# Preparing the queries in seven parts, in the same block as the first keys of a cross attention

**Profiler page.** How to read it: one execution, slowest core, us unless ns; L and a number is a source line. 1 busy time by engine, 2 the same in 40 slices (tenths; PEclk the granted TensorE clock), 3 DMA queues, 4 the chain that set the end, 5 groups by cost and what they waited for, 6 DMA issues and landing times. The chain is left out here.

```text
span 1505.0 us, 65303 instructions
## 1 busy us (share of the span) xinstructions
PE 1374.8 (91%) x29999; PEld 927.9 (62%) x29999; DVE 856.4 (57%) x1328; ACT 713.9 (47%) x1049; POOL 502.0 (33%) x665
## 2 busy tenths in 40 slices
PE   1556999999999999999999999999999867999868
PEld 1511576666667667676766666767666655457427
DVE  5332666676766666766666676766666405511421
ACT  1221466656656666665666666656665421210013
POOL 0013344444544444445444444544443104000000
PEclk9775999999999999999999999999999977999989
DMA  5012333333333333333433433333322029000441
GB/s 104 0 30 58 79 67 79 88 66 65 67 79 71 67 83 83 66 65 70 80 67 71 90 73 65 65 78 73 68 67 59 3 81 248 25 1 0 120 116 50
DMA packets 250353, 104.86 MB, mean 70 GB/s; under 512 B 210208, under 2 KB 241760, under 8 KB 250080
## 3 DMA queue, kind: packets, MB, share of 16 engines
q1 hardware_dynamic: 247242, 98.52, 29.6%
q10 hardware_dynamic: 2838, 2.16, 0.5%
HBM read 95.73 MB, written 4.91 MB: 67 GB/s over the span
## 5 line engine op out<-in xcount | busy, mean ns | idle before, releaser
L712 ACT ACTIVATE a_pt<-score 128x896 f32<-128x896 f32 x384 | 352.3, 918 | 249.9 <-PE score L612 128.3
L612 PE MATMUL score<-a_q_max,a_kT 32*128 32x112 f32 x6144 | 441.0, 281 | 5.1 <-ACT a_pt L712 5.0
L593 PE MATMUL wide<-a_kT,a_q_cur 32*112 32x512 f32 (+1 forms) x1536 | 420.4, 623 | 14.8 <-DVE a_kT L862 7.6
L873 DVE TENSOR_REDUCE a_m_part<-wide 112x2 f32<-112x1024 f32 x256 | 312.6, 1221 | 180.9 <-PE wide L593 176.9
L612 PEld LDWEIGHTS score<-a_q_max,a_kT 32*128 32x128 f32 x6144 | 372.9, 186 | 6.9 <-ACT a_pt L712 6.9
L785 POOL TENSOR_TENSOR a_sq<-kc 128x512 f32<-128x512 f32 x192 | 216.8, 1129 | 446.0 <-ACT kc L726 373.4
L667 PE MATMUL acc<-a_pt,a_v 128*32 128x56 f32 x12288 | 233.2, 216 | 1.5 <-issue 1.4
L593 PEld LDWEIGHTS wide<-a_kT,a_q_cur 32*112 32x112 f32 x1536 | 105.7, 171 | 188.4 <-issue 157.5
L556 PE MATMUL key<-a_yT,wk 128*32 128x512 f32 (+1 forms) x1536 | 203.6, 600 | 16.6 <-DVE a_yT L907 9.7
L875 DVE TENSOR_REDUCE a_m_part<-wide 112x2 f32<-112x920 f32 x128 | 142.6, 1114 | 123.2 <-PE wide L602 123.2
L667 PEld LDWEIGHTS acc<-a_pt,a_v 128*32 128x32 f32 x12288 | 175.1, 110 | 45.6 <-issue 2.2
(11 more groups left out here) (234 smaller groups left out, 1607.3 us busy)
## 6 DMA issues: line engine op xcount, KB each, us to landing
a_r_wide<-a_r_rows SPq DMA_DIRECT2D x256, 175.8 KB
y<-in_ctx_dram SPq DMA_DIRECT2D x128, 184.0 KB
w_up<-in_Wg_dram SPq DMA_DIRECT2D x12, 352.0 KB
w_up<-in_Wu_dram SPq DMA_DIRECT2D x12, 352.0 KB
w_down<-in_Wd_dram SPq DMA_DIRECT2D x12, 352.0 KB
a_r_rows<-a_r SPq DMA_DIRECT2D x96, 23.2 KB, 2.0
y<-in_ctx_dram SPq DMA_DIRECT2D x128, 1.5 KB
y<-in_ctx_dram SPq DMA_DIRECT2D x128, 2.0 KB
```

Source lines behind the costliest of these rows:

```text
L593: m = pe.matmul(ps[0:PR, j % 2, 0:w], q_cur[n.par][r, g, :], kT[n.par][g][r, c * BANK:c * BANK + w], start=True, stop=True)
L612: m = pe.matmul(score[:, j % 2, k * PR:(k + 1) * PR], kT[it.par][g][r, t * 128:(t + 1) * 128], q_max[g][r, 0, :], start=True, stop=(t < KT ...
L712: act.activation(pt[e % 2][:].rearrange("p j k q -> p j (k q)"), score[:, :, 0:4 * PR], ACT.Exp).then_inc(probs_done, 1)
L873: ins = dve.tensor_reduce(m_part[g][0:PR, pairs, c], ps[0:PR], AX.X, ALU.max)
```

**Old kernel.**

- time, median of 3 runs: 1508.6 us (1500.91 to 1510.85)
- the profiled execution's own time: 1506.87 us
- its span: 1505.0 us
- TensorE matmuls (PE): 1374.8 us, 91%
- VectorE (DVE): 856.4 us, 57%
- ScalarE (ACT): 713.9 us, 47%
- GpSimd (POOL): 502.0 us, 33%
- mean granted TensorE clock: 0.958 of full speed

**Reference program.**

```python
x = x + xattn(layernorm(x), ctx)              # x (32, 56, 256), ctx (32, 1500, 128)
x = x + ffn(layernorm(x))

def xattn(x, y):                              # 16 heads of 16
    y_main, y_dca = y[:, :-16], y[:, -16:]
    q = _ln((x @ Wq + bq).reshape(b, s1, H, HD), qn_w, qn_b)      # normalised by head
    k, v = _ln(y_main @ Wk + bk, kn_w, kn_b), y_main @ Wv + bv
    k_dca, v_dca = ...                        # the same for y_dca, with its own weights
    return (_attn(q, k, v) + _attn(q, k_dca, v_dca)) @ Wo + bo
```

**Modification.** The query block is gone. Its work is cut into seven parts of two tiles (256 tokens) and moves into the attention's block, in ten steps that take the place of iterations -3 and -2. Step s holds one key unit of the first two sequences and, each for another part: T (transpose of part s), M0 and M1 (last product of part s-3), P (projection of part s-1) and B (second transpose of part s-2). These units go around four PSUM banks, those of `score` and of one `wide` buffer, which the attention uses later; x lies in the buffer of the attention's output, the normalised and squared parts in the value buffers and in a key buffer, the query weights in a probability buffer. The mean and variance of x come from bn_stats and bn_aggr on VectorE, and the input loads are issued by two engines' queues: weights of the keys and the first context by SyncE, x in three pieces and the query weights by ScalarE. GpSimd multiplies the queries by their rstd, and it takes most of the memsets; the memsets of the value buffers come after the ten steps. `key_weights`, `place_value_bias` and `query_weights` do the same work on the weights as before.

```diff
--- before.py
+++ after.py
@@ program
             shared = AttentionShared(env, part)
-            project_queries(env, shared)
             attention(env, shared)
-def project_queries(env, sh):
...
+class QueryParts:
+    N = NT // 2
+    STEPS = N + 3
+    W = 2 * D
+    BANKS = 4
+    def __init__(self, env, sh, v, kT, pt, score, wide, sb):
+        self.score, self.wide = score, wide
+        self.x = env.ctxT[:].rearrange("p g t -> p (g t)")[:, 0:NT * D].rearrange("p (n d) -> p n d", d=D)
+        v0, v1 = (t[:].rearrange("p t c -> p (t c)") for t in v)
+        w = self.W
+        self.pairs = [v0[:, w * p:w * p + w] for p in range(6)] + [v1[:, 0:w]]
+        self.squares = [v1[:, w * p:w * p + w] for p in range(1, 6)] + [kT[1][0][:, w * k:w * k + w] for k in range(2)]
+        weights = pt[1][:].rearrange("p j k q -> p (j k q)")
+        self.wq = weights[:, 0:2 * D].rearrange("p (c h d) -> p c h d", c=2, d=HD)
+        self.bq = weights[:, 2 * D:3 * D].rearrange("p (h d) -> p h d", d=HD)
+        self.means = weights[:, 3 * D:3 * D + 3 * H].rearrange("p (k h) -> p k h", h=H)
+        self.wk_in = [kT[0][0][:, 0:D], kT[0][0][:, D:2 * D]]
+        self.wkT = kT[0][0][:, 2 * D:4 * D]
+        self.xnT = sh.qt[:, G:2 * G]
...
+        self.units = []
+        for s in range(self.STEPS):
+            for name, p in (("T", s), ("M0", s - 3), ("M1", s - 3), ("P", s - 1), ("B", s - 2)):
+                if 0 <= p < self.N:
+                    self.units.append((name, p))
+    def has(self, p):
+        return 0 <= p < self.N
...
+    def ps(self, bank):
+        return (self.score if bank < 2 else self.wide)[:, bank % 2]
...
         acc = ctx.enter_context(nc.psum_tensor("acc", [128, BANK], F32))
+        qp = QueryParts(env, sh, v, kT, pt, score, wide[1], sb)
...
+        X_LOADS = ((0, 4), (4, 9), (9, NT))
...
+        FIRST_KEYS = ((-3, 0, 0), (-3, 0, 1), (-3, 0, 2), (-3, 1, 0), (-2, 1, 1), (-2, 1, 2),
+                      (-2, 0, 0), (-2, 0, 1), (-2, 0, 2), (-2, 1, 0))
+        VAR_STEP = 6
...
@@ sync
+            sp.dma_start(ident[:], a["ident"]).then_inc(keys_loaded, 16)
+            sp.dma_start(sh.tab[:], sh.table).then_inc(keys_loaded, 16)
+            for k, name in enumerate(("Wk", "Wv")):
+                half(qp.wk_in[0], name, k, 0).then_inc(keys_loaded, 16)
+            sp.dma_start(qp.wk_in[1], a["Wkv_dca"][:, 0:D]).then_inc(keys_loaded, 16)
...
+            sp.wait_ge(zeroed, 1)
+            sh.load_y(sp, a, 0)
+            for k, name in enumerate(("Wk", "Wv")):
+                half(sh.wv[0], name, k, 1).then_inc(values_loaded, 16)
+            sp.dma_start(sh.wv[1][:], a["Wkv_dca"][:, D:2 * D]).then_inc(values_loaded, 16)
...
@@ tensor
...
+            def bank_free(unit, p):
+                bank, used = qp.place(unit, p)
+                if used > 0:
+                    pe.wait_ge(q_free[bank], used)
+                return qp.ps(bank)
+            def turn_part(unit, p, src):
+                ps = bank_free(unit, p)
+                for g in range(G):
+                    for n in range(2):
+                        m = pe.transpose(ps[:, (2 * g + n) * 128:(2 * g + n + 1) * 128], src[:, n * D + g * 128:n * D + (g + 1) * 128], ident[:])
+                m.then_inc(q_full, 1)
+            def project_part(p):
+                ps = bank_free("P", p)
+                pe.wait_ge(w_ready, 1)
+                wait_taken(pe, "T", p)
+                for n in range(2):
+                    for c in range(G):
+                        m = pe.matmul(ps[:, n * D:(n + 1) * D], qp.xnT[:, c, (2 * p + n) * 128:(2 * p + n + 1) * 128],
+                                      qp.wq[:, c].rearrange("p h d -> p (h d)"), start=(c == 0), stop=(c == 1))
+                m.then_inc(q_full, 1)
+            def queries_part(p, md):
+                ps = bank_free(f"M{md}", p)
+                wait_taken(pe, "B", p)
+                pe.matmul(ps, qp.q_mat[:, md, :], qp.pairs[p], start=True, stop=True).then_inc(q_full, 1)
+            def prepare(s):
+                b, g, c = FIRST_KEYS[s]
+                if s == VAR_STEP:
+                    unit_var(At(-2))
+                unit_k(At(b), g, c)
+                if qp.has(s):
+                    pe.wait_ge(x_normed, s + 1)
+                    turn_part("T", s, qp.pairs[s])
+                if qp.has(s - 3):
+                    for md in range(2):
+                        queries_part(s - 3, md)
+                if qp.has(s - 1):
+                    project_part(s - 1)
+                if s == 1:
+                    place_value_bias()
+                if qp.has(s - 2):
+                    pe.wait_ge(q_normed, s - 1)
+                    turn_part("B", s - 2, qp.x[:, 2 * (s - 2):2 * (s - 1)].rearrange("p n d -> p (n d)"))
...
+            key_weights()
+            for s in range(qp.STEPS):
+                prepare(s)
+            for bank in range(qp.BANKS):
+                pe.wait_ge(q_free[bank], qp.uses(bank))
+            pe.wait_ge(b_copied, 1)
+            pe.wait_ge(values_loaded, 16 * N_VALUES_LOADED)
...
@@ scalar
+            x_rows = a["x"].rearrange("b s d -> (b s) d").rearrange("(n p) d -> p n d", p=128)
+            for i, (n0, n1) in enumerate(X_LOADS):
+                act.dma_start(qp.x[:, n0:n1], x_rows[:, n0:n1]).then_inc(x_loaded[i], 16)
+            act.dma_start(qp.wq, a["Wq"].rearrange("(c k) (h d) -> k c h d", k=128, d=HD)).then_inc(queries_loaded, 16)
+            act.dma_start(qp.bq.rearrange("p h d -> p (h d)"), a["bq_rows"]).then_inc(queries_loaded, 16)
+            act.dma_start(qp.ln_cols[:, 0:6], a["ln_cols"]).then_inc(queries_loaded, 16)
+            act.dma_start(qp.bv_cols[:], a["bv_cols"]).then_inc(queries_loaded, 16)
             act.preload_act_table_set("natural_log_exp_and_others")
...
+            def take_bank(unit, p):
+                return qp.ps(wait_unit(act, unit, p)), q_free[qp.place(unit, p)[0]]
+            def prepare(s):
+                b, g, c = FIRST_KEYS[s]
+                ev_k(At(b), g, c)
+                if qp.has(s):
+                    ps, free = take_bank("T", s)
+                    act.activation(qp.xnT[:, :, qp.tokens(s)], ps.rearrange("p (g t) -> p g t", g=G), ACT.Copy).then_inc(free, 1)
+                if qp.has(s - 3):
+                    ps, free = take_bank("M1", s - 3)
+                    act.activation(sh.qt[:, G:2 * G, qp.tokens(s - 3)], ps.rearrange("p (g t) -> p g t", g=G), ACT.Copy).then_inc(free, 1)
+                if qp.has(s - 1):
+                    wait_taken(act, "P", s - 1)
+                    act.activation(qp.squares[s - 1].rearrange("p (n d) -> p n d", n=2), qp.x[:, 2 * (s - 1):2 * s], ACT.Square).then_inc(q_squared, 1)
+                if s == VAR_STEP:
+                    rstd_start(At(-2))
+                if qp.has(s - 2):
+                    ps, free = take_bank("B", s - 2)
+                    if s == 2:
+                        act.wait_ge(w_ready, 1)
+                    act.activation(qp.pairs[s - 2], ps, ACT.Identity, scale=qp.ln_cols[:, 6:7], bias=qp.ln_cols[:, 7:8]).then_inc(free, 1)
+                if qp.has(s - 1):
+                    rows = slice(2 * (s - 1), 2 * s)
+                    act.wait_ge(q_var, s)
+                    act.activation(qp.rstd_q[:, rows], qp.var_q[:, rows], ACT.Ln).then_inc(q_ln, 1)
+                    act.wait_ge(q_ln, s)
+                    act.activation(qp.rstd_q[:, rows], qp.rstd_q[:, rows], ACT.Exp, scale=-0.5).then_inc(q_r0, 1)
...
+            key_weights()
+            for s in range(qp.STEPS):
+                prepare(s)
+            act.wait_ge(v_zeroed, N_V_ZEROED + 4)
@@ gpsimd
+                last = (at.stop - 1) // (2 * 128)
+                for md in range(2):
+                    wait_taken(pool, f"M{md}", last)
...
+            def prepare(s):
+                b, g, c = FIRST_KEYS[s]
+                if s == VAR_STEP:
+                    square_r0(At(0))
+                squares(At(b), g, c)
+                if qp.has(s - 1):
+                    pool.wait_ge(q_rstd, s)
+                    rows = slice(2 * (s - 1), 2 * s)
+                    values = qp.x[:, rows].rearrange("p n (h d) -> p (n h) d", d=HD)
+                    pool.tensor_tensor(values, values, qp.rstd_q[:, rows].rearrange("p n h -> p (n h)").unsqueeze(2).broadcast_to([128, 2 * H, HD]),
+                                       ALU.mult).then_inc(q_normed, 1)
+                if s == qp.STEPS - 1:
+                    queries(At(0))
...
+            for s in range(qp.STEPS):
+                prepare(s)
...
@@ vector
...
+            def norm_part(p):
+                for n in range(2):
+                    ins = dve.tensor_scalar(qp.pairs[p][:, n * D:(n + 1) * D], qp.x[:, 2 * p + n], qp.moments[:, 2 * p + n, 0:1],
+                                            qp.rstd_x[:, 2 * p + n:2 * p + n + 1], ALU.subtract, ALU.mult)
+                ins.then_inc(x_normed, 1)
...
+            def prepare(s):
+                if qp.has(s - 3):
```

(209 more changed lines are left out.)

244 lines of the change are left out of this document (17 added, 227 removed).

**Predicted.** It took TensorE as the limit from the first score matmul on. That matmul at about 84 us (20 + 9 + 34 + 12 + 9) instead of 135.3 gains 51 us, plus 0 to 6 at half clock: 1457 us, range 1441 to 1482.

**Effect.** Change in run time: -4.2%.

| | before | after |
|---|---|---|
| median | 1509.72 us (1500.91 to 1511.64, 4 runs) | 1447.15 us (1442.84 to 1453.13, 4 runs) |
| the profiled execution's own time | 1506.87 us | 1449.94 us |
| its span | 1505.0 us | 1448.2 us |
| TensorE matmuls | 1374.8 us, 91% | 1371.9 us, 95% |
| mean granted clock | 0.958 | 0.967 |

The ratio is 0.9583, with a 95% interval of 0.9554 to 0.9613: 4.2% faster. The medians differ by 62.6 us, the two profiled spans by 56.8 us.

The account below looks back on a forecast made before the run.

Parts of the forecast that it names:

- The place of the gain: Whole kernel: the change touches only the first 135 us of 1505; from the first score matmul on, both do the same work.
- The sum to the first score: Start of the kernel: the first score matmul at about 84 us instead of 135.3, a gain of 51 us.
- 20 us to the first context: Start of the kernel: 20 us until the first context is turned, with the input and weights loading on two queues.
- the two short steps: First of the ten steps: two short ones that wait for the query weights, 9 us together.
- the five full steps: Middle of the ten steps: five full ones with the variance, 34 us together, about 6.4 us of TensorE for each.
- three thin steps: Last of the ten steps: three thin ones, 12 us together.
- hand-over waits: Ahead of the first score matmul: 9 us of waits for hand-overs, added to the steps.
- What sets a step: Full steps: TensorE's 5.3 us per part plus a key unit's 1.06 us, with ScalarE's and VectorE's shares fitting beside it.
- The loads on two queues: Start of the kernel: input and weights now load on two queues, counted within the 20 us to the first context.
- The spread of the scales: Ahead of the first score matmul: the key scales' spread, behind a last wait of 7.62 us before, hides behind the last steps.
- The stretch at half clock behind it: Behind the wait for the key scales: the stretch at half clock may be shorter, counted as 0 to 6 us.
- The way to the other side: The ten steps: hand-overs don't overlap, half clock stays, 13 us each; first score near 150 us, about 1523 us; slower 0.02.

**Why the prediction was right, and where its terms were off.**

**The main cause.** The change takes 57.9 us off the time of the first score matmul (135.29 to 77.42 us) because TensorE no longer waits for whole-tensor steps of the other engines: until that matmul it is without work for 75.1 us before and 26.2 us after, and as many matmul records take 60.2 us before and 51.3 after, at a mean granted clock of 0.81 and 0.98. What does it is the overlap of the parts. With the same units in the same block, the keys still among them, but each part run to its end before the next, the first score came at 134.60 us and the kernel took 1510.9 us, a ratio to the kernel before of 1.0003 (0.998 to 1.0025). The place of the keys is the second share: with the parts overlapping and the keys behind them, the first score came at 105.75 us and the kernel took 1478.35 us. With neither, the first score came at 153.13 us in one run, so the cut into parts, with the rest of the change, costs 17.8 us, the overlap gives back 47.4 and the place of the keys another 28.3. The two shares depend on each other: without overlap the place of the keys is worth 18.5 us, since the last three key units and the spread of their scales then stand behind the last part, from 124.37 to 134.60 us. What else the change holds (statistics of x by bn_stats, which with the earlier loads bring the first transpose of the normalised x from 34.40 to 22.61 us, moved memsets, no block boundary) was in all these runs too: without the overlap it gained nothing, and what it is worth beside the overlap was not measured.

**The place of the gain: right.** The prediction looked only at the first 135 us. Ahead of the steady part the profiled pair gains 58.0 us; the steady part itself loses 3.3 us and the part behind it gains 2.1.

**The sum to the first score: 84 us forecast, 77.42 measured.** Of its terms, 20 us to the first context were right (the first key matmul at 20.74 us); the two short steps took 7.0 us instead of 9; the five full steps took 32.1 us, from 27.76 to 59.82, instead of 34. For the end, three thin steps of 12 us together and 9 us of hand-over waits were 21 us, and 77.42 - 59.82 = 17.6 us were needed. The waits were not what was mis-sized: from the first key matmul to the first score TensorE is without work for 56.7 - 47.9 = 8.8 us, 5.9 of them in that last stretch. The work was: 9 + 34 + 12 = 55 us in the sum, 47.9 us of busy time measured. The sum gave a part 5.3 us of TensorE, from rows of the kernel before, and in the steps without key units it took 4.56 us; and the wait for the query weights in the two short steps did not come.

**What sets a step: the size right, the reason only partly.** The prediction took TensorE's sum, 5.3 us for a part and 1.06 for a key unit, as the step's length, and ScalarE's and VectorE's shares as fitting beside it. Two full steps in the middle took 5.89 us each, with TensorE busy for 5.70 and 5.67 us of them, and the mean of the five was 6.4. But with the key units put behind the queries, the steps took 5.89 us too, with TensorE busy for 4.56: a loop through three engines sets it, from the projection over VectorE's bias add, ScalarE's square and ScalarE's copy of the transposed queries to the product of the next step and the next projection. The copy stands behind the square in ScalarE's program, so TensorE waited 1.33 us for it in each full step, and the key unit of about 1.2 us goes into that wait. That is why ten key units cost a net 4.3 us among the queries and 34.9 us behind them (from the first key matmul to the first score, the spread of the scales included).

**The loads on two queues: worth nothing here.** The prediction counted them among what makes the start early. With all of these loads issued by one engine the first key matmul came 1.7 us later, and the first score at 77.24 instead of 77.42 us; the kernel took 1450.11 us in one run, within the 1442.84 to 1453.13 us of the kernel after. The delay was gone by the fifth key unit. The Trainium skill (Trainium Kernel Development and Optimization, Key Constraints) says that loads issued by several engines run on the same 16 DMA engines and that this only saves issue time; the trace agrees, with those 1.7 us.

**The spread of the scales: right, but for 2.17 us.** The prediction let it hide behind the last steps. VectorE waits 1.46 us for it instead of 9.57, and TensorE 2.17 us instead of 7.62; it is still what the first score waits for. With the keys put behind the queries the wait of TensorE was back at 9.80 us.

**The stretch at half clock behind it.** The prediction counted 0 to 6 us of gain there, and 0.1 us was measured. From the first score matmul to the first one for the exponential the kernels take 34.6 and 34.5 us, both at a mean clock of 0.75.

**The way to the other side** that the prediction named was that the hand-overs don't overlap and that the clock stays low, with steps of 13 us and the first score near 150 us. That is what happens when the parts are run one after the other: 13.66 to 15.56 us from one projection to the next, the first score at 134.60 us, products of 2.05 us where 1.10 us is the full speed, and no gain. In the kernel after the order of the units prevents it. The Trainium skill (Perfetto Trace Analysis, Matmuls) advises that independent matmul groups rotate through PSUM banks so that their evacuation overlaps the next group's matmuls. The runs agree: both orders rotate through the same four banks, and only the one whose neighbouring units belong to different parts, and so do not wait for each other, overlaps (5.89 us between two projections in the middle of the stretch, instead of 13.66 or more).

**The total: 1457 us forecast, 1447.15 us measured,** inside the range. Of the 9.9 us, 6.6 are the earlier first score. The rest lies within the spread of the executions: the profiled pair differs by 56.9 us in its own times, the medians by 62.6.

**What to carry to other kernels.**

A stage made of whole-tensor steps on several engines costs the sum of the steps; cut it into parts and order the instructions so that neighbours belong to different parts, since the cut alone gains nothing (first score at 134.60 us without overlap, 77.42 with it). Then look for the loop that still sets the step, by taking out a filler and seeing whether the step gets shorter: here it stayed at 5.89 us, so that units of another stage of the length of the remaining wait go in nearly free. Keys whose scales make a round trip through DRAM go ahead of the end of such a stretch, not behind it: TensorE's last wait was 2.17 us among the queries and 9.80 us behind them.

**What was not expected of the hardware.**

**A clock that fell late in the steady part.** The kernel after lost 3.3 us in its steady part: TensorE is busy for 1048.5 us of it instead of 1041.0, with as many records (27886), and waits 4.2 us less. In the last iteration the granted clock went down to its lower level while TensorE was nearly always busy. The kernel after, two stretches of 20 us:

```profile
1145.00:1165.00 20.00, 19.18 (x336) 16.81 (x336) 0.90 (x3) 5.60 (x7) 1.04 (x3) 0.54 0.01 2
1085.00:1105.00 20.00, 17.46 (x530) 13.65 (x526) 13.14 (x21) 10.98 (x16) 2.33 (x5) 1.00 0.31 80
```

The same place in the kernel before:

```profile
1200.00:1220.00 20.00, 16.16 (x468) 13.76 (x462) 1.44 (x5) 8.11 (x10) 1.12 (x4) 1.00 0.01 3
...
1220.00:1230.00 10.00, 4.73 (x123) 4.03 (x110) 0.90 (x3) 2.89 (x3) 1.03 (x3) 0.55 0.04 10
```

In the ten us ahead of the first stretch TensorE was busy for 8.1 of 10 us in the kernel after, and for 8.0 at the same place in the kernel before, which kept the full clock there. The kernel before fell too, but only at about 1221.0 us, 4 us before its last value matmul; the kernel after fell at about 1146.6 us, 23 us before it, and the four other kernels 23 to 32 us before theirs. Why the one fell so much later stays open.

**The clock of the first microseconds is better read from durations.** The granted clock stands at 1.00 from the start in every profile, but the first key unit of the kernel after took 1.94 us at 20.74 us, as long as the 1.93 us of the first one in the kernel before, at a granted clock of 0.50, and the second one, at 23.65 us, took 1.06 us. So the mean clocks of stretches that begin at 0 are likely somewhat too high; the busy times are not affected.
